# The four spread products of the k roots, issued as one group with one signal

### What does this kernel compute?

```python
def _layer(x, wqkv, qs, ksc, wo, lg, lb, w1, b1, w2, b2):
    h = shift_token(x)
    q, k, v = jnp.split(h @ wqkv, 3, axis=-1)      # 8 heads of 64
    q = l2norm(q) * qs
    k = l2norm(k) * ksc                            # t / norm(t) by head and token
    q, k = rotary_xpos(q, k)
    o = local_attention(q, k, v)                   # windows of 64, own and the one before
    x = x + o @ wo
    h = layernorm(shift_token(x)) * lg + lb
    a, g = jnp.split(h @ w1 + b1, 2, axis=-1)
    return x + (a * gelu(g)) @ w2 + b2

x = x + 0.5 * transformer(layernorm(x))            # 2 layers
x = x + state_space_layer(layernorm(x))
x = x + 0.5 * transformer(layernorm(x))            # the same 2 layers
```

### Which lines change?

The four spreads stand together at the place that the fourth had, behind the centring product, and only the last of them signals. The scaling of each piece of k, and the next Ln into the rows of roots, wait for that one signal. The waits that stood between the spreads stay, in places where what they guard is still ahead of them.

```diff
-            def spread_k(g, p):
+            def spread_k(g):
                 ...
                 pe.wait_ge(k_root_done, g + 1)
-                rows = slice(32 * p, 32 * p + 32)
-                nc.tensor.matmul(bank(B_SPREAD[p]), head_row[rows, :], rk_rows[rows, :], start=True, stop=True).then_inc(k_spread, 1)
+                for p in range(PAIRS):
+                    rows = slice(32 * p, 32 * p + 32)
+                    mm = nc.tensor.matmul(bank(B_SPREAD[p]), head_row[rows, :], rk_rows[rows, :], start=True, stop=True)
+                mm.then_inc(k_spread, 1)
...
                 ssm_product(k - 10, "xms", "xsq", B_S_XMS, mean_w, s_sq[:])
                 if item(k - 5):
+                    pe.wait_ge(probs_copied, 8 * (k - 5) + 3)
+                if item(k - 4):
+                    pe.wait_ge(swap_done, 8 * (k - 4) + 8)
+                ln_center(k - 5)
...
                 if of_unit(k - 10):
                     pe.wait_ge(S["yd"], k - 9)
-                spread_k(k - 4, 0)
...
-                spread_k(k - 4, 1)
...
-                    pe.wait_ge(S["xln"], k - 9)
-                spread_k(k - 4, 2)
...
-                ln_center(k - 5)
...
-                spread_k(k - 4, 3)
+                spread_k(k - 4)
...
-                    act.wait_ge(k_spread, PAIRS * (g - 1) + PAIRS)
+                    act.wait_ge(k_spread, g)
...
-                dve.wait_ge(k_spread, PAIRS * g + p + 1)
+                dve.wait_ge(k_spread, g + 1)
```

More of the change, by code:

```diff
@@ L739, in step @@
                 if item(k - 5):
[L740 to L744, removed]
-                spread_k(k - 4, 0)
[L746 to L749, removed]
-                spread_k(k - 4, 1)
-                if item(k - 4):
-                    pe.wait_ge(k_ln, k - 3)
-                if of_unit(k - 10):
-                    pe.wait_ge(S["xln"], k - 9)
-                spread_k(k - 4, 2)
-                if item(k - 5):
                     pe.wait_ge(probs_copied, 8 * (k - 5) + 3)
@@ L761, in step @@
                 if item(k - 4):
-                    pe.wait_ge(swap_done, 8 * (k - 4) + 6)
-                spread_k(k - 4, 3)
+                    pe.wait_ge(k_ln, k - 3)
+                if item(k - 5):
+                    pe.wait_ge(o_copied, 4 * (k - 5) + 3)
+                if item(k - 5):
+                    pe.wait_ge(o_copied, 4 * (k - 5) + 4)
+                if item(k - 4):
+                    pe.wait_ge(q_ln, k - 3)
+                if item(k - 4):
+                    pe.wait_ge(swap_done, 8 * (k - 4) + 4)
+                if item(k - 4):
+                    pe.wait_ge(swap_done, 8 * (k - 4) + 6)
+                if of_unit(k - 10):
+                    pe.wait_ge(S["xln"], k - 9)
+                if of_unit(k - 10):
+                    pe.wait_ge(S["yd"], k - 9)
+                spread_k(k - 4)
                 if item(k - 4):
```

### Where does the old version spend its time?

The page is one execution under the profiler, slowest core; times in us unless marked ns, Lnnn a source line. Parts: engine busy times, 40 slices in busy tenths (PEclk is TensorE's granted clock), DMA queues, the critical chain, the costliest instruction groups (busy, mean ns, idle before and its releaser), DMA issues.

```text
span 786.7 us, 19468 instructions
## 1 busy us (share of the span) xinstructions
PE 707.9 (90%) x6408; PEld 436.1 (55%) x6408; DVE 532.6 (68%) x1849; ACT 594.2 (76%) x1690; POOL 552.7 (70%) x464
## 2 busy tenths in 40 slices
PE   3678899898999999999999999989898998989864
PEld 1345565556566564564565556646565656666542
DVE  3356676959585857857857768676776769595712
ACT  2249696969788795996986968969696969697852
POOL 2768886898869784676872774859896888778310
PEclk9979999999999999999999999999999999999998
DMA  5311110302020300201001002020100102010200
GB/s 158 93 32 38 21 49 15 86 2 55 1 55 2 82 2 1 73 15 41 9 9 41 15 1 68 15 63 25 32 25 13 43 1 56 2 41 1 69 15 14
DMA packets 16051, 27.15 MB, mean 35 GB/s; under 512 B 2313, under 2 KB 9937, under 8 KB 14929
## 3 DMA queue, kind: packets, MB, share of 16 engines
q1 hardware_dynamic: 15952, 25.90, 13.3%
HBM read 8.08 MB, written 1.05 MB: 12 GB/s over the span
## 4 chain that ended last, share of the span: by engine, by line
PE 61%; DVE 13%; issue 10%; ACT 10%; POOL 3%; DMA 1%; SPq 1%; POOLq 0%; DVEq 0%; ACTq 0%
PE psum L475 7%; PE psum L488 7%; PE psum L449 6%; DVE sc L1248 5%; PE psum L250 5%; PE psum L459 5%; PE psum L252 5%; PE psum L251 5%; PE psum L405 3%; ACT L912 3%; PE psum L534 2%; ACT pr L1006 2%; PE psum L495 2%; PE psum L395 2%; PE psum L413 2%
## 5 line engine op out<-in xcount | busy, mean ns | idle before, releaser
L1006 ACT ACTIVATE pr<-sc,shift 128x128 f32<-128x128 f32 x512 | 198.2, 393 | 1.7
L1533 POOL TENSOR_TENSOR t_sin<-t_swap,rope_l 128x512 f32<-128x512 f32 x128 | 163.6, 1280 | 21.6 <-DVE t_swap L1219 21.6
L1558 POOL TENSOR_TENSOR pr<-pr,r_sum 128x512 f32<-128x512 f32 x128 | 135.7, 1061 | 61.3 <-DVE r_sum L1259 61.3
L1248 DVE CUSTOM_DVE_ANT_0 sc<-psum,mask,neg_rq 128x128 f32<-128x128 f32 x512 | 143.2, 343 | 17.2 <-PE psum L449 17.2
L1211 DVE TENSOR_TENSOR t_cos<-psum,rope_l 128x512 f32<-128x512 f32 x128 | 87.5, 684 | 65.7 <-ACT sq L954 45.7
L1006 ACT ACTIVATION_READ_ACCUMULATOR pr<-sc,shift 128x1 f32 x512 | 98.5, 192 | 0.0
L1219 DVE STREAM_SHUFFLE t_swap<-psum 128x512 f32<-128x512 f32 x128 | 94.5, 738 | 0.0
L954 ACT ACTIVATE sq<-psum 128x512 f32<-128x512 f32 x128 | 74.7, 600 | 19.3 <-PE psum L252 18.9
L449 PE MATMUL psum<-k_sb,q_sb 64*64 64x128 f32 x2048 | 68.8, 276 | 20.5 <-DVE hn L1285 17.1
L1547 POOL TENSOR_TENSOR k_sb<-t_cos,t_sin 128x512 f32<-128x512 f32 x64 | 83.9, 1321 | 2.5
L1550 POOL TENSOR_TENSOR q_sb<-t_cos,t_sin 128x512 f32<-128x512 f32 x64 | 82.3, 1286 | 4.6 <-PE psum L449 4.3
(11 more groups left out here) (128 smaller groups left out, 1505.0 us busy)
## 6 DMA issues: line engine op xcount, KB each, us to landing
v_a<-v_b SPq DMA_DIRECT2D x16, 512.0 KB, 4.5
v_a<-v_b SPq DMA_DIRECT2D x16, 256.0 KB, 5.4
w_qk<-in_w_qk SPq DMA_DIRECT2D x4, 512.0 KB, 6.6
H<-XS SPq DMA_DIRECT2D x16, 128.0 KB, 3.1
H<-XS SPq DMA_DIRECT2D x16, 127.5 KB, 3.6
w<-in_w SPq DMA_DIRECT2D x4, 341.0 KB, 5.6
X<-in_x SPq DMA_DIRECT2D x4, 256.0 KB, 4.8
w_v<-in_w_v SPq DMA_DIRECT2D x4, 256.0 KB, 5.9
```

The lines of the kernel that those rows point to most:

```text
L1006: e = nc.scalar.activation(pr[:, m % 2, i, :], sc[:, m % 2, i, :], ACT.Exp, bias=shift[:, m % 2, i:i + 1], scale=-1.0, accum_out=p_sum[:, ...
L1248: op = nc.vector.tensor_tensor_reduce(sc[:, m % 2, i, :], psum[:, B_SCORE[m][h], p * 128:(p + 1) * 128], mask[:, m % 2, :], neg_rq[:, m, p ...
L1533: nc.gpsimd.tensor_tensor(seq_view(t_sin[:, c % 2, :]), seq_view(t_swap[:, c % 2, :]), rope_l[:, layer_of(g), t:t + 1, :].to_broadcast([12 ...
L1558: nc.gpsimd.tensor_tensor(p, p, r_sum[:, m % 2, heads].unsqueeze(2).to_broadcast([128, HALF, 128]), ALU.mult)\
```

### How long did it take before?

| | before |
|---|---|
| median of 3 runs | 790.09 us (789.54 to 791.84) |
| profiled execution, its own time | 788.5 us |
| its span in the trace | 786.7 us |
| granted TensorE clock, mean | 0.988 of full speed |
| PE busy | 707.9 us (90%) |
| DVE busy | 532.6 us (68%) |
| ACT busy | 594.2 us (76%) |
| POOL busy | 552.7 us (70%) |
| chain that ended last: PE, DVE, issue, ACT, POOL | 61%, 13%, 10%, 10%, 3% |

### Did it help?

New time over old: 1.0223, so slower.

With the four products in one piece the kernel takes 806.69 us (median of 4 runs, 805.99 to 806.84), beside 789.82 us for the kernel before (median of 4 runs, 787.09 to 791.84). The ratio on record is 1.0223, with a 95% interval of 1.0208 to 1.0238; the two medians alone give 1.0214.

The account below looks back on a forecast made before the run. TensorE was taken to set the pace around the change. From 790.1 us, eleven plain steps add 14.3 and the state-space steps 0.4, rounded down to 804 us, range 799 to 807; slower was given 0.94.

Parts of the forecast that it names:

- TensorE sets the pace around the change, and the three early spreads cost nothing in their gap: Before the centring product: three spreads run together in 1.13 us while VectorE adds, so they cost nothing there.
- Four spreads end where one ended: Behind the centring product: three spreads took 1.13 us against 1.12 for one, so four should end near 520.0.
- The scores of a plain step come 1.3 us later: Steps without state-space work: four scalings take 2.5 us from 520.09, moving the scores from 521.36 to about 522.7; eleven steps, 14.3 us.
- A state-space step loses 0.1 us: Four state-space steps: spreads end near 469.5, scalings near 472.1, scores start about as before (472.19); perhaps 0.1 us more each.
- The sum, 804.8 us, rounded down to 804 for small gaps that close: Whole kernel: 790.1 + 14.3 + 0.4, rounded down to 804 us for small gaps expected to close.
- The delay of the scores might be swallowed later in each plain step: Rival: unmoved waits absorb the delay, state-space steps keep 1 us each; about 787 us. Chances: faster 0.02, within 0.3% 0.04.

### Why was the prediction right in its mechanism and short in its sum?

The main cause of the loss is that three scalings of k on VectorE came onto the chain. Before, they ran while TensorE did the centring product; with one signal behind that product none can begin until all four spreads are done, and the scores wait for all four scalings, 2.48 us. In a plain step, one without state-space work, this put the scores 1.41 us later. With every product left in its old place and only the signal moved to the fourth, the kernel took 808.58 us, more than the changed kernel's 806.69 us; with three of the scalings cut to 8 of 256 positions and the products at their new place it took 786.05 us, beside 788.41 us for the kernel before.

The step of the prediction that failed is its sum: 1.3 us for each plain step, 0.1 us for each state-space step, and a rounding down for gaps that would close, 13.9 us in all. The first two measured 1.41 us and 0.22 to 0.27 us, and no gap closed.

The steps, one by one:

- *TensorE sets the pace around the change, and the three early spreads cost nothing in their gap.* Right in a plain step: the centring product begins 0.83 us after the start of VectorE's second residual add, for which it waits, in the kernel before and 0.84 us in the changed one, with the gap filled or empty.
- *Four spreads end where one ended.* Right within 0.05 us: four took 1.14 us, one 1.12 us. The Trainium skill, "TensorE: Matmul & The Clock Gate", section "Part 3: Packing small matmuls — row/col tiling", says that small products in different groups of 32 rows run at the same time; the trace agrees by these two numbers.
- *The scores of a plain step come 1.3 us later.* The first term that was too small: from the start of that add to the scores it went from 4.36 to 5.77 us, 1.41 us. The forecast's own rows give 1.34 us (522.7 less 521.36), so rounding took 0.04 us of each step. The four scalings were sized well (2.5 us foretold, 2.48 measured), but they began 0.05 us later than taken, and the scores began 0.15 us behind the last of them and not 0.1. Ten plain steps grew by 1.36 to 1.42 us, 13.9 us together.
- *A state-space step loses 0.1 us.* Too small as well: 0.22 to 0.27 us each, 0.94 us in all. From add to scores it went from 5.53 to 5.77 us. The forecast took the old start of the scores from the chain (472.19), where the timeline has it at 472.12; the rest is the later start of the scalings and of the scores, as in a plain step. The trade that was foretold is there: with the signal moved and the products left apart such a step lost 1.30 to 1.37 us, so the shorter products gave back about 1.1 us.
- *The sum, 804.8 us, rounded down to 804 for small gaps that close.* No row showed such a gap, and none closed before the last step. Eleven plain steps at 1.4 us, 0.94 us for the state-space steps and 0.33 us in the stretch up to the first residual add, whose cause no run singles out, make 16.7 us, close to the distance of the medians (806.69 less 789.82, 16.87 us), where 13.9 was forecast. By the ratio the kernel comes to 790.09 times 1.0223, 807.7 us, just past the upper end of 807; the ratio's interval goes from 16.4 to 18.8 us of loss, so it holds the 16.7 but leaves about 1 us open.

So the side and the mechanism were right, and the size was short by about 2.8 us: 1.1 us from the plain steps (11 times 0.1), 0.5 us from the state-space steps, 0.8 us from the rounding of the sum, and 0.3 us from the start.

*The delay of the scores might be swallowed later in each plain step*, the way to no loss: it was not, in ten of eleven, which grew by 1.36 us or more. In the last plain step the profiled execution did get it back, but by the clock and not by the schedule. Here are the windows of the kernel before around the last products of the probabilities with the values, and around the last gates of the feed-forward part (columns: window, length, busy us and instructions of PE, PEld, DVE, ACT and POOL, granted clock, DMA share, GB/s):

```profile
753.00:759.00 6.00, 4.67 (x72) 4.20 (x72) 0.31 (x1) 3.19 (x7) 1.21 (x1) 0.72 0.00 0
770.00:776.00 6.00, 3.74 (x10) 2.88 (x11) 0.67 (x2) 1.60 (x4) 1.26 (x1) 0.72 0.00 0
```

and the same two places in the changed kernel:

```profile
770.00:774.00 4.00, 3.16 (x72) 2.78 (x72) 0.00 (x0) 2.63 (x6) 0.83 (x1) 1.00 0.00 0
787.00:794.00 7.00, 6.64 (x17) 4.83 (x18) 0.81 (x2) 2.06 (x3) 0.11 (x1) 0.54 0.00 0
```

Before, the products with the values ran mostly at the lower level of the clock (1.2 GHz; four of them took 0.43 us), and after at the full 2.4 GHz (0.29 us), which gave 1.5 us back; the last gates stayed longer at the lower level after (7.0 us to the next product and not 6.1) and lost 0.9 us. TensorE had waited 2.59 us and 2.58 us before the first of these places, so the wait does not tell the two apart. Another 2.0 us of the 18.1 us between the two spans is the last store: the span ends 2.7 us after its issue before and 4.7 us after.

### What carries over to other kernels?

A signal should come where the first consumer could start on it: here four products that run at once on TensorE share one signal at a cost of 0.04 us a step, but the group was a gain (782.17 us beside 788.41) only ahead of the centring product, where all four scalings still run beside TensorE's work. When a piece of work moves, ask first what its consumers were hidden under, and only then what gap it filled. Here the delay on the chain was paid in ten of eleven plain steps, so a forecast should not be rounded towards a gap that no row shows.

### What did the runs show that was not expected?

Four signals in place of one on products that run together did not make the hand-over longer: with the four products at their new place, VectorE began 3.10 us after the start of the second residual add with four signals and 3.14 us with one. The Trainium skill, "TensorE: Matmul & The Clock Gate", section "The cost: per-tile semaphore tail", says that every added signal lengthens the end of such a group by some 26 ns; for a first consumer that needs only the first product, as here, the measurement goes the other way by 40 ns. What four signals do to the end of the last product is not seen in these runs, since three scalings lie between it and the scaling that waits for it.

The end of the kernel varies by some microseconds among six kernels whose last part is the same. In the six traces the span ended either 2.7 us or 4.6 to 4.9 us after the issue of the last store. And the last plain step came out 1.4 to 1.5 us shorter than its fellows would have it in three kernels: the change, the kernel with only the signal moved, and the one with short scalings. In these three the last products with the values had the full granted clock (1.00 in the stretches that hold them); in the other three many of them ran at the lower level (0.50, four products in 0.43 us and not 0.29). Single executions of these kernels are therefore compared step by step, and not by their ends.
